# Moving GpSimd's bias additions, three products and the attention's projection within the tile loop of a fused attention and state-space kernel

## The diff under test

In `POOL_C`, the products of steps 44, 48 and 60 leave POOL, and DVE does them. The four additions of the output bias to x (`ADD_AT`, 256 elements each, for the tile of the attention stage) move on POOL from steps 53, 54, 59 and 60 to 31, 32, 35 and 36. On PE the projection out of the attention (`O`) and the scores `S1` come ahead of the layer's output `OUT` of the tile before, and its V, S3 and T1 pieces are reordered behind; on DVE the residual, the second norm's statistics and their uses move up by three steps, the use of `OUT` goes back by one to two, the convolution comes one step earlier, and ACT's steps follow these.

```diff
 
 
 FINISH_AT, STAGED_AT = 2, 3
-OUT_AT = (13, 16)
-SHIFT_AT = (1, 14, 17, 20, 34, 36, 44, 46)
+OUT_AT = (15, 17)
+SHIFT_AT = (1, 12, 17, 22, 34, 36, 44, 46)
 Y_AT = (30, 31, 58, 59)
-YS_AT, YM_AT, HS_AT = 0, 2, (9, 11)
-X1_AT, X1S_AT, X1M_AT = 16, 16, 17
+YS_AT, YM_AT, HS_AT = 0, 1, (9, 11)
+X1_AT, X1S_AT, X1M_AT = 13, 13, 14
 X_AT, XM_AT, MASK_AT = 23, 29, 51
-V_AT = (18, 21)
-CONV_AT, SILU_AT = (27, 28, 31, 32), (29, 30, 33, 34)
+V_AT = (20, 21)
+CONV_AT, SILU_AT = (26, 27, 30, 31), (28, 29, 32, 33)
 ZS_AT = (52, 53, 11, 12)
 STEP_AT = (40, 41, 49, 50)
 
-EXP_AT = (3, 16, 19, 22, 36, 39, 46, 48)
-TURNED_AT = (10, 21, 24, 28, 37, 42, 48, 52)
+EXP_AT = (4, 14, 19, 24, 36, 39, 46, 48)
+TURNED_AT = (10, 22, 25, 28, 37, 42, 48, 52)
 YR_AT, YZ_AT = 2, (3, 3, 3, 3)
 H_AT, TH_AT = (6, 7, 7, 8), (9, 10)
-X1R_AT, X1Z_AT = 17, (18, 18, 19, 19)
-MIX_AT = (22, 22, 23, 23)
-XR_AT, XZ_AT, AFFINE_AT = 24, (29, 30, 33, 36), (55, 56)
+X1R_AT, X1Z_AT = 14, (15, 15, 16, 16)
+MIX_AT = (19, 19, 20, 20)
+XR_AT, XZ_AT, AFFINE_AT = 24, (31, 32, 33, 36), (55, 56)
 Q_AT, K_AT, C_AT = (58, 59), (61, 61), (1, 1, 3, 11)
-PRE_AT, THU_AT = (26, 27, 30, 31), (28, 29, 32, 34)
+PRE_AT, THU_AT = (25, 26, 29, 30), (27, 28, 31, 33)
 KEEP_AT, LOG_AT = (53, 54), 35
 THZ_AT = (51, 52, 11, 12)
 XD_AT, SP_AT, B_AT = 36, (38, 40, 48, 50), (62, 63, 3, 5)
 
-ADD_AT = (53, 54, 59, 60)
-DTU_AT, OUT_ADD_AT = (45, 46, 54, 55), (18, 21)
+ADD_AT = (31, 32, 35, 36)
+DTU_AT, OUT_ADD_AT = (45, 46, 54, 55), (20, 22)
 
 BEHIND = {
-    -1: ("S0", "B2", "C2", "B3", "YN"), 0: ("T0", "C3", "Z2", "Z3"), 1: ("OUT", "S1"), 2: ("O", "S2", "V0"), 3: ("S3", "V1", "T1", "X"),
-    4: ("PV0", "T2", "U0"), 5: ("PV1", "U1", "T3", "PV2"), 6: ("U2", "PV3", "U3", "S4"), 7: ("XD", "S5", "T4"),
+    -1: ("S0", "B2", "C2", "B3", "YN"), 0: ("T0", "C3", "Z2", "Z3"), 1: ("S1", "O"), 2: ("OUT", "S2"), 3: ("X", "V0", "V1", "T1"),
+    4: ("S3", "U0", "PV0", "T2"), 5: ("PV1", "U1", "T3", "PV2"), 6: ("U2", "PV3", "U3", "S4"), 7: ("XD", "S5", "T4"),
     8: ("DT0", "DT1", "PV4", "T5"), 9: ("S6", "S7", "PV5", "DT2"), 10: ("T6", "DT3", "PV6"),
     11: ("Z0", "T7", "Z1"), 12: ("XN", "PV7", "Q0", "Q1"), 13: ("K0", "K1", "B0"),
     14: ("B1", "C0", "C1"),
 }
 
-POOL_C = (0, 1, 4, 8, 12, 16, 17, 18, 20, 21, 24, 25, 28, 29, 30, 32, 33, 34, 36, 40, 44, 48, 52, 60)
+POOL_C = (0, 1, 4, 8, 12, 16, 17, 18, 20, 21, 24, 25, 28, 29, 30, 32, 33, 34, 36, 40, 52)
```

## The program it belongs to

```python
# x: (128, 64, 256).  Layer 0: attention over 16 heads, softmax over the keys, then
q = (xn @ q_w + q_b); k = (xn @ k_w + k_b); v = (xn @ v_w + v_b) * mask      # xn = layer_norm(x)
y = softmax(q k^T) v                                                          # per head
h = layer_norm(y) * (1 + scale) + shift                                       # scale, shift from emb
x = x + silu(h) @ out_w + out_b
# Layer 1: state-space block, 512 channels of 16 states each
xn = layer_norm(x) * (1 + scale) + shift
x_in, z = split(xn @ in_proj_w)
u = silu(causal_conv4(x_in) + conv_b)
dt_r, B, C = split(u @ x_proj_w);  dt = softplus(dt_r @ dt_proj_w + dt_proj_b)
for t in range(64):
    h = h * exp(dt_t * A) + (dt_t * u_t) * B_t        # (512, 16)
    y_t = sum_n h * C_t
y = (y + u * D) * silu(z)
return x + gate * (y @ out_proj_w)
```

## Baseline

| | |
|---|---|
| time, median of 3 runs | 2704.07 us (2698.49 to 2714.2) |
| the profiled execution: its time | 2702.68 us |
| its span | 2700.9 us |
| DVE busy | 2417.3 us (89%) |
| POOL busy | 2221.0 us (82%) |
| PE busy | 1989.1 us (74%) |
| ACT busy | 1627.8 us (60%) |
| chain that ended last | POOL 46%, issue 27%, DVE 12%, PE 8%, ACT 4% |

### Its profile

How to read it: one execution, slowest core, us unless ns; L and a number is a source line. 1 busy time by engine, 2 the same in 40 slices (tenths; PEclk the granted TensorE clock), 3 DMA queues, 4 the chain that set the end, 5 groups by cost and what they waited for, 6 DMA issues and landing times.

```text
span 2700.9 us, 38422 instructions
## 1 busy us (share of the span) xinstructions
PE 1989.1 (74%) x10696; PEld 931.1 (34%) x10696; DVE 2417.3 (89%) x3261; ACT 1627.8 (60%) x2901; POOL 2221.0 (82%) x1572
## 2 busy tenths in 40 slices
PE   5788777777877777787778877777787778776543
PEld 3443233343434334343333434333343423322111
DVE  2448999999999999999999999999999999999987
ACT  2457666756656665666666566666666666665532
POOL 0018898989889898988989898898989889899997
PEclk9798898898878889887887878788887988867765
DMA  4033224433332443333344333334424233434330
GB/s 126 26 96 78 65 69 102 102 92 83 90 73 69 102 102 87 85 86 75 74 102 102 74 98 77 75 84 102 102 71 101 72 77 78 102 94 94 94 86 8
DMA packets 166905, 227.86 MB, mean 84 GB/s; under 512 B 31089, under 2 KB 83217, under 8 KB 166738
## 3 DMA queue, kind: packets, MB, share of 16 engines
q1 hardware_dynamic: 163186, 222.43, 34.4%
q10 hardware_dynamic: 3552, 3.84, 0.4%
HBM read 175.24 MB, written 50.99 MB: 84 GB/s over the span
## 4 chain that ended last, share of the span: by engine, by line
POOL 46%; issue 27%; DVE 12%; PE 8%; ACT 4%; DMA 1%; SPq 1%; POOLq 1%; DVEq 0%; ACTq 0%
POOL bu L446 34%; POOL hp L454 9%; DVE hp L895 5%; DVE hp L904 2%; POOL xt L435 2%; PE front L1029 2%; POOL gate L467 1%; PE acc L1138 1%; ACT z L517 1%; DVE stats L804 1%; DVE pre L868 1%; PE front L1057 1%; PE front L1061 1%; DMA rep<-staged 1%; POOL stage L460 1%
## 5 line engine op out<-in xcount | busy, mean ns | idle before, releaser
L446 POOL TENSOR_TENSOR bu<-rep,b_rep 128x512 f32<-128x512 f32 x1024 | 1526.3, 1504 | 280.3 <-DVE hp L895 259.9
L895 DVE TENSOR_TENSOR_SCAN hp<-da,bu 128x512 f32<-128x512 f32 x1024 | 1229.0, 1210 | 110.0 <-ACT da L628 76.2
L628 ACT ACTIVATE da<-rep,a_col 128x504 f32<-128x504 f32 x1024 | 702.2, 688 | 423.4 <-DVE hp L895 404.7
L1138 PE MATMUL acc<-hp,sel_red 128*32 128x512 f32 x2048 | 355.1, 773 | 372.0 <-DVE hp L904 340.6
L904 DVE TENSOR_TENSOR hp<-hp,c_rep 128x512 f32<-128x512 f32 x640 | 551.6, 864 | 0.0
L454 POOL TENSOR_TENSOR hp<-hp,c_rep 128x512 f32<-128x512 f32 x384 | 512.7, 1335 | 0.0
L1029 PE MATMUL front<-xm,w_in 128*128 128x512 f32 x512 | 295.0, 707 | 55.7 <-ACT stage L529 26.7
L1138 PEld LDWEIGHTS acc<-hp,sel_red 128*32 128x32 f32 x2048 | 45.4, 121 | 568.6 <-issue 349.3
L460 POOL TENSOR_TENSOR stage<-stage,u 128x512 f32<-128x512 f32 x64 | 102.5, 1602 | 147.5 <-DVE stage L888 147.5
L1123 PE MATMUL front<-xd,sel_bc 96*128 96x512 f32 x256 | 154.7, 727 | 25.7 <-DVE prob L835 16.0
L1029 PEld LDWEIGHTS front<-xm,w_in 128*128 128x128 f32 x512 | 101.7, 220 | 206.7 <-issue 105.9
(11 more groups left out here) (110 smaller groups left out, 2888.9 us busy)
## 6 DMA issues: line engine op xcount, KB each, us to landing
rep<-staged SPq DMA_DIRECT2D x512, 256.0 KB, 6.3
staged<-stage SPq DMA_DIRECT2D x64, 512.0 KB, 4.3
xz<-in_x SPq DMA_DIRECT2D x16, 512.0 KB
xt<-in_x SPq DMA_DIRECT2D x16, 512.0 KB, 8.2
gate<-gate_rows SPq DMA_DIRECT2D x32, 256.0 KB, 4.0
x_rows<-xt SPq DMA_DIRECT2D x16, 512.0 KB, 4.8
x_keep<-x_rows SPq DMA_DIRECT2D x16, 512.0 KB, 4.5
out_x<-gate SPq DMA_DIRECT2D x16, 512.0 KB, 3.2
```

Of the source, the lines that this page charges most:

```text
L446: nc.gpsimd.tensor_tensor(bu[:, k % BU_RING], rep4[:, c % 2, 1, q], b_rep[:, g], ALU.mult).then_inc(bu_ready, 1)
L628: nc.scalar.activation(seqs(da[k % 2][:])[:, :, 1:T], seqs(rep4[:, c % 2, 0, q])[:, :, 1:T], ACT.Exp, scale=a_col[:, u:u + 1]).then_inc(da ...
L895: v.tensor_tensor_scan(hp[:, k % HP_RING], da[k % 2][:], bu[:, k % BU_RING], 0.0, ALU.mult, ALU.add).then_inc(scanned, 1)
L1138: ins = t.matmul(acc[SD * q:SD * q + SD], sel_red[:], hp[:, (n * QD + q) % HP_RING], start=False, stop=(n % NG == NG - 1), tile_position=( ...
```

## Expected

The prediction took VectorE to bound the tile, with GpSimd the limit from step 40 to the next step 0. Net 2 us plus 1 less 0.8 gave 2.2 us in 14 tiles, about 31 us: 2673 us, range 2636 to 2706.

## Measured

Change in run time: +3.0%.

The changed kernel takes 2784.95 us (median of 4 runs, 2784.25 to 2796.48) against 2708.4 us for the kernel before (now 4 runs, 2698.49 to 2714.2): a ratio of 1.0296, 95% interval 1.0259 to 1.0333. It is 3% slower. The profiled execution took 2796.48 us, the highest of the four; its span is 2794.7 us.

What follows compares the result with a forecast made beforehand.

Steps and rivals of the forecast that it cites:

- VectorE carries the tile: Steady loop: VectorE's scan, product and side work follow nearly without a gap, in a tile of about 159.6 us.
- Relief of GpSimd from step 40 to step 0 gives a net 2 us a tile: Step 40 to next step 0: GpSimd loses some 8.5 us of queue; 4.0 us gained less 2.0, net 2 a tile.
- The estimate for stretched products: Step 40 to next step 0: VectorE's products, lengthened beside GpSimd's queue, were to get 2.5 us a tile shorter.
- The three added products: Step 40 to next step 0: three more products on VectorE were to cost 2.0 us a tile.
- the wait of 1.53 us at step 0: VectorE's wait for bu at step 0, blamed on GpSimd's load; all 1.53 us was to go.
- Additions at steps 31 to 36 spill 0.8 us a tile into VectorE: Steps 31 to 36: GpSimd has about 1 us slack a step, so stretched VectorE products cost 0.8 us a tile.
- Projection and the scores S1 ahead of the layer's output keep 1 us of the 1.67 us wait: VectorE's wait for pair 1's scores, behind the layer's output on TensorE: 1 us of 1.67 counted as kept.
- The way to the slower side: VectorE limits everywhere, added products count 2.0 us, stretching moves to steps 31 to 40: 2 us a tile slower; chance 0.11.
- the sum's list of terms: Per tile: net 2 us from GpSimd's relief, 1 us from earlier scores, less 0.8 us for moved additions; 2.2 us gained.

## Review

### Why the prediction was wrong

The main cause of the 3% is two lines of constants for which the prediction had no term. They move the convolution one step earlier on ACT and DVE. But TensorE forms its inputs U1 and U2 (the second and third 128 channels of x_in) where it did, each behind the sum of four steps over the states, which waits for DVE's latest product by C. ACT now reaches the tap that it computes from U1 at step 26 and the one from U2 at step 29, and stands there 4.95 and 5.75 us. The decay factors `da` of the next step, queued behind, come late, and VectorE waits 2.91 and 3.29 us at the scans of steps 27 and 30 in a typical tile. With these two lines alone added to the kernel before it took 2782.7 us (ratio 1.0272); with these two lines alone put back in the changed kernel it took 2700.6 us (0.9981); and with the early steps kept but U1 and U2 formed ahead of the sums, 2700.4 us (0.9976).

Point by point:

- *VectorE carries the tile.* That holds: it is busy 87 to 91% in every kernel here. Of the 93.8 us by which the span grew, its idle time is 67.6 us and its longer busy time 26.2 us.
- *Relief of GpSimd from step 40 to step 0 gives a net 2 us a tile.* Wrong: with GpSimd's part alone (four additions and three products moved) the kernel took 2718.1 us, 0.46% slower than before. The estimate for stretched products, 2.5 us a tile, was about right: those that VectorE had from step 40 on became 2.95 us a tile shorter. Two other terms failed. The three added products cost not 2.0 but 2.94 us a tile, since one of them, of step 44, stands beside GpSimd itself and takes 1.67 us. And the wait of 1.53 us at step 0, put down to bu, isn't made by GpSimd's load: over the eleven turns of the loop it is 1.08 to 1.61 us in the kernel before and 1.05 to 1.47 us with GpSimd relieved, with several releasers (da, bu, the sum, none). It is 0 at step 0 of tiles 1, 13 and 14, the bodies in front of which the loop doesn't turn. So it belongs to the turn of the loop.
- *Additions at steps 31 to 36 spill 0.8 us a tile into VectorE.* They were not timed apart from the three products; together the two cost 12 us of 2706. But in that kernel VectorE's products of steps 31 to 39 took what they did, within 3 ns in the mean; those of steps 51 and 53 grew, from 0.65 and 0.78 us to 0.99 and 1.15.
- *Projection and the scores S1 ahead of the layer's output keep 1 us of the 1.67 us wait.* Right in kind and somewhat small: without the convolution's steps and GpSimd's part the kernel took 2684.8 us, 20.4 us less than before, 1.5 us in each of 14 tiles. The 1.67 us were one tile's; the wait was 0.99 us in the mean of eleven. It went, a wait of 0.80 us for the scores of pair 3 came, and waits before scans became 0.8 us shorter between steps 2 and 18.
- *The way to the slower side (products count in full, stretching moves, the projection opens a wait; 2734 us).* The direction came true, the mechanism not: products and additions together cost 12 us and the projection gained 20. (2 us in 14 tiles would have been 2732 us.)

The step that failed is the sum's list of terms: it put the convolution at nothing, without a reason, though the diff moves four of its tuples and the description of the change names it. The runs showed 77 us in that place. The trace of before held the warning. This is ACT's timeline of the kernel before, the tap from U1:

```profile
1535.91 0.78 ACT L573 ACTIVATE pre<-front,conv_b,conv_w 128x512 f32<-128x512 f32 x1 [1.56 <-PE front L1029]
```

ACT already stood 1.56 us for U1 at step 27. Moved one step ahead it only stands longer, and what is behind it in the queue is held.

The parts do not add up simply. Each line gives the ratio of medians with and without one part, on two different backgrounds:

| part | alone on the kernel before | on top of the other parts |
|---|---|---|
| convolution one step earlier | 1.027 | 2784.95 / 2700.61 = 1.031 |
| GpSimd's additions and products | 1.005 | 2784.95 / 2781.48 = 1.001 |
| projection and second norm earlier | 0.993 | 2781.48 / 2782.72 = 1.000 (without GpSimd's part) |

While the waits for U1 and U2 bind, the gain of the projection vanishes. With both parts in, the stretch from step 2 to 18 is 2.6 us a body shorter than with the convolution's alone, and the one from 18 to 34 is 2.2 us longer, 1.3 of it waits before scans and 0.8 the wait for the scores of pair 3.

Left open is how much U1 and U2 each add, and how much of the loss is TensorE's clock (below). Nor is the split between waits and longer instructions settled. Between the profiled executions VectorE's idle time before scans grew by 60.7 us and its silu of u by 21.3 us (64 of them, 813 to 1147 ns in the mean). With the convolution's lines alone the silu takes 1176 ns and with GpSimd's part alone 843. But it is at 1042 ns in the changed kernel with the convolution put back and at 1070 with U1 and U2 ahead of the sums, and neither loses anything. So this stretching costs time but doesn't make the loss alone. With U1 and U2 ahead VectorE is busy 15 us longer than with the convolution put back and idle 25 us less, so that run doesn't price the waits alone either.

### What to carry to other kernels

When a change shifts many places in in-order queues, write down for every shifted reader when its input is made and what stands behind it. A reader that already waits should not be moved ahead of work that the limiting engine needs; either its producer moves too (here U1 and U2 ahead of the sums), or it stays. And test a bundle in parts: here one part gave 0.7%, one cost 0.5%, and one cost 2.7% and hid the other two.

### What the runs showed of the hardware

After its longer waits TensorE works at a lower clock, and here that work (the sum of four steps, then U1 or U2) is what ACT and VectorE wait for. The sum and U1 of the kernel before, with no wait ahead of them:

```profile
1532.31 1.07 PE L1138 MATMUL acc<-hp,sel_red 128*32 128x512 f32 x8
...
1533.89 1.99 PE L1029 MATMUL front<-xm,w_in 128*128 128x512 f32 x4
```

The same two in the changed kernel:

```profile
1584.69 1.94 PE L1138 MATMUL acc<-hp,sel_red 128*32 128x512 f32 x8 [4.89 <-DVE hp L904]
...
1587.57 3.11 PE L1029 MATMUL front<-xm,w_in 128*128 128x512 f32 x4
```

Granted clock (PEclk) and busy time, from the kernel before (the sum, U1, and the later sum with U2 after 4.30 us of idle time):

```profile
core 0: us, PE busy (x) PEld busy (x) DVE busy (x) ACT busy (x) POOL busy (x), PEclk, DMA share, GB/s
1532.31:1533.30 0.99, 0.99 (x9) 0.15 (x8) 0.89 (x1) 0.99 (x3) 0.99 (x2) 1.00 1.06 215
1533.89:1535.70 1.81, 1.81 (x8) 0.82 (x5) 1.81 (x2) 0.47 (x1) 1.81 (x3) 1.00 1.28 168
1541.20:1546.80 5.60, 5.59 (x14) 1.40 (x14) 4.84 (x6) 1.31 (x4) 4.56 (x4) 0.51 0.01 1
```

and from the changed kernel, the sum, the attention's product and U1 after 4.89 us of idle time:

```profile
core 0: us, PE busy (x) PEld busy (x) DVE busy (x) ACT busy (x) POOL busy (x), PEclk, DMA share, GB/s
1584.69:1590.50 5.81, 5.80 (x28) 2.45 (x29) 4.33 (x5) 1.08 (x3) 5.81 (x5) 0.55 1.07 215
```

At the full level (1.00, 2.4 GHz) the sum takes 1.07 us and U1 1.99 us. At or near the half level (0.50, 1.2 GHz), behind an idle stretch of 4.3 to 6.2 us, the sum takes 1.93 or 1.94 us, U1 3.11 and U2 3.78. So in the changed kernel sum and U1 took 2.0 us more than the same two in the tile of before. Not every wait does this: with U1 and U2 formed ahead of the sums, a sum behind 3.17 us of idle time still took 1.07 us. The Trainium skill, "TensorE: Matmul & The Clock Gate", Part 1, says that the array's clock is at half rate by default and that activity releases it; the trace agrees with the 0.50 after idle stretches.

Which of VectorE's instructions are stretched beside GpSimd is plain in the rows. The scan, with `da` in PSUM, has a mean of 1210 to 1212 ns in every kernel. The product, with both inputs in SBUF, takes 0.65 to 1.84 us, and the silu of u, both in SBUF, 0.66 to 1.77 us. In the tile of before a product that starts at 1426.61, 0.03 us behind a GpSimd product of 1.26 us, takes 1.78 us. The Trainium skill, "SBUF — State Buffer", section "SBUF: two separate sides", describes a port pair that a VectorE instruction with two SBUF inputs and a GpSimd instruction that reads SBUF take in turn, each for its whole length; the rows agree. So VectorE's instructions gain from relief of GpSimd only where such a one meets it less often, and here one of the added products met it anew.
